# A vision tower on eight cores: division behind the value products in the second attention, the mask of the third on TensorE, layer norms by a scaled identity, and a column of ones in the first attention's values

## The chip, the cores and the metric

The kernel runs on the 8 cores of one Trainium2 chip. Each core takes 2 of the 16 images through the whole network; there is no traffic between the cores. The metric is the device time of the slowest core in microseconds. What follows calls the engines by the profile's names: PE (TensorE; PEld is its weight load), DVE (VectorE), ACT (ScalarE), POOL (GpSimd), SP (SyncE, which issues most DMAs).

## What is computed

An image of 7 x 7 patches is turned into tokens by convolutions; with two class tokens each image has T = 51 tokens of width D = 192. Four blocks follow, each an attention and a feed-forward part, each with a layer norm before it and a residual sum behind it:

```python
h = concat(cls_tok, tokenizer(x))
h = h + rwkv(_layernorm(h))          # norm 0
h = h + ffn(_layernorm(h))           # norm 1
h = h + attention1(_layernorm(h))    # norm 2: 24 softmaxes of 8-wide heads over two key groups each
h = h + experts(_layernorm(h))       # norm 3
h = h + attention2(_layernorm(h))    # norm 4: 12 heads of 64
h = h + soft_experts(_layernorm(h))  # norm 5
h = h + attention3(_layernorm(h))    # norm 6: 12 heads of 16, causal mask
h = h + top2_experts(_layernorm(h))  # norm 7
```

A layer norm is `(x - mean) / sqrt(var + 1e-5)`; an attention is `softmax(q k^T * scale) v`, then a projection. All is float32.

## The kernel before

**Layout.** The two images of a core share the 128 partitions: tokens of image 0 in rows 0 to 50, of image 1 in rows 64 to 114. `h` is token-major, 128 x 192. PSUM is one tensor `ps` of 8 banks of 512 float32. Every engine runs its own hand-written program; semaphores order them. The stages run one after the other, so the time is a chain through all of them.

**Fills.** `stay_warm` (L183) issues products of an idle tile that nobody reads, so that PE has work while it would wait; the table `WARM` (L65) says how many go where. They show as L186.

**Layer norm.** `normalize_dve` (L486) takes statistics and their aggregate (L483, L484), copies the projection's result from PSUM to `h` (L494), and waits for ACT, which makes the square root (L515). Then come the reciprocal (L498), in norm 5 a product with `live` (L500), and two normalizing instructions (L510) into `xn`, one for each half. `layernorm_pe` (L537) transposes each half as it comes (L542, L544). ACT copies the first out of PSUM (L519, L521), DVE the second (L532, L534). Norms 4 and 6, and norm 0, take `h` from SBUF, the others a projection's PSUM bank.

**Attention 1.** `attn_pe` (L763) makes queries and keys, scores (L798, L799), values (L806, L809) and the residual. DVE takes the maxima and subtracts (L1002 to L1015); ACT takes three exponentials (L945). PE transposes the 24 probability tiles, four to a bank (L822), ACT copies all six banks (L948). `weigh_narrow` multiplies values (stationary, 32 columns, of which 8 are in use) with transposed probabilities (moving, 64 columns) (L832). Meanwhile DVE sums the exponentials, inverts the sums, spreads them (L1021 to L1023), PE transposes them (L877), ACT copies them (L952), and DVE multiplies (L1028) into six chunks of 128 rows, which the projection adds (L566).

**Attention 2.** Two halves of six heads: DVE maximum and subtraction (L1046, L1047), ACT exponential (L945), DVE sum, reciprocal, and division of the exponentials (L1051, L1052, L1054), PE transposes behind each (L822), ACT copies. `weigh_wide` (L847) gives the output already transposed, in two banks, copied by DVE (L1058) and ACT (L956); then the projection of six chunks. Beside it POOL splits expert weights into two parts (L1455, L1457).

**Attention 3.** As the second, but DVE adds the causal mask first (L1044), and the division stands behind the value products (L859), in the copy out of PSUM (L1060). That output is token-major, so PE transposes it once more (L911) and ACT copies it (L960).

**Queues.** ACT loads a function table at each change of function; `load_table` (L178) asks for the next one (Sqrt for the norm) as the last work of each stage. SP waits for `resid` before it loads the weights of the next attention (L1661, L1672), and POOL waits for `resid` and `ln_xn` before it clears buffers (L1698, L1709). A float32 product is written as one call and shows as two PE rows; a transpose shows as one.

## Time and profile before

| | us |
|---|---|
| median of 3 runs | 244.14 (243.14 to 244.71) |
| profiled execution | 243.1 |
| its span on core 1, the slowest | 241.3 |
| spans of all cores | 239.0 to 241.3 |
| PE busy | 225.1 (93%) |
| DVE busy | 121.1 (50%) |
| ACT busy | 99.1 (41%) |
| POOL busy | 56.5 (23%) |

The span goes from the first to the last instruction of a core. Busy PE includes the fills (L186), 50.1 us. A row of the timeline gives the start, the length, engine and line, operation, what it writes and reads, and in brackets how long the engine had been idle and who released it; "x12" means that twelve in a row are merged into one line.

### The profile page before, as it was taken

How to read it: one execution, taken by the hardware profiler on the slowest of the kernel's cores; microseconds unless marked ns; L12 is line 12 of the kernel's file. 1: busy time of each engine (PE TensorE's matmuls, PEld its weight loads, DVE VectorE, ACT ScalarE, POOL GpSimd, SP SyncE). 2: the span in 40 equal slices, each digit the busy share in tenths (PEclk: the TensorE clock that was granted, in tenths of full speed). 3: DMA queues.
4: the chain of work that ended last, by engine and by line, in shares of the span. 5: the costliest groups of instructions: out<-in, count | busy, mean ns of one | idle time of the engine just before them, and what ended most of it. 6: DMA issues, size and time to landing. Idle time of an engine off the chain costs nothing.

```text
span 241.3 us, 4644 instructions; the slowest of 8 cores (239.0 to 241.3 us)
## 1 busy us (share of the span) xinstructions
PE 225.1 (93%) x1867; PEld 171.4 (71%) x1867; DVE 121.1 (50%) x340; ACT 99.1 (41%) x195; POOL 56.5 (23%) x76
## 2 busy tenths in 40 slices
PE   7999999799999999999798999989999899999794
PEld 3686658386777899999484656976877567669793
DVE  1867866713694522213536449694343344363633
ACT  2634136273096601004325458765335122572113
POOL 5898940800000400076493000000000010000000
PEclk9999999999889999999999999999999999999999
DMA  4999999995000663699994093000000000000000
GB/s 109 256 257 222 383 314 326 341 334 213 5 0 3 183 234 109 185 268 252 270 275 130 11 279 152 3 0 3 0 0 3 0 3 0 3 0 3 0 3 13
DMA packets 9622, 31.03 MB, mean 129 GB/s; under 512 B 1744, under 2 KB 3100, under 8 KB 9248
## 3 DMA queue, kind: packets, MB, share of 16 engines
q1 hardware_dynamic: 9456, 30.14, 42.7%
q10 hardware_dynamic: 144, 0.59, 0.7%
q8 instruction: 15, 0.25, 0.4%
q14 instruction: 7, 0.06, 0.1%
HBM read 30.64 MB, written 0.08 MB: 127 GB/s over the span
## 4 chain that ended last, share of the span: by engine, by line
PE 74%; DVE 15%; DMA 3%; issue 2%; ACT 2%; SPq 1%; DVEq 0%; ACTq 0%
PE ps L1134 9%; PE ps L186 9%; PE ps L1158 7%; PE ps L1145 5%; PE ps L1375 5%; PE ps L1395 4%; DMA early<-in_pl_w 3%; PE ps L783 3%; PE ps L566 3%; PE ps L1364 2%; DVE early L405 2%; PE ps L1365 2%; PE ps L822 2%; PE ps L778 2%; PE ps L1332 2%
## 5 line engine op out<-in xcount | busy, mean ns | idle before, releaser
L186 PE MATMUL ps<-idle 128*128 128x512 bf16 x191 | 50.1, 393 | 1.3 <-POOL idle L1685 1.3
L186 PEld LDWEIGHTS ps<-idle 128*128 128x128 bf16 x191 | 19.1, 103 | 18.8 <-issue 3.8
L181 ACT ACT_TABLE_LOAD x21 | 26.9, 1283 | 1.1 <-PEq L1913 0.7
L1178 ACT ACTIVATE early<-ps 128x408 f32<-128x408 f32 (+2 forms) x18 | 7.6, 423 | 39.3 <-PE ps L1145 30.3
L1134 PE MATMUL ps<-xm,big_w 128*128 128x102 f32 (+1 forms) x192 | 23.2, 270 | 0.0
L1237 DVE TENSOR_TENSOR ht<-early,ps 128x408 f32<-128x408 f32 (+2 forms) x18 | 8.5, 471 | 28.6 <-ACT early L1178 19.7
L1134 PEld LDWEIGHTS ps<-xm,big_w 128*128 128x128 f32 (+1 forms) x192 | 21.5, 182 | 0.8
L1158 PE MATMUL ps<-big_w,ht 128*128 128x192 f32 (+1 forms) x96 | 18.4, 331 | 1.3 <-DVE ht L1237 1.3
L1711 POOL MEMSET early<- 128x384 f32 x1 | 0.4, 418 | 68.8 <-DVE xn L510 68.8
L1158 PEld LDWEIGHTS ps<-big_w,ht 128*128 128x128 f32 (+1 forms) x96 | 15.3, 190 | 1.6 <-DVE ht L1237 1.5
L387 POOL TENSOR_SCALAR early<-ident,vec 96x96 f32<-96x96 f32 x27 | 14.3, 547 | 3.3 <-DMA ident<-in_ident 3.3
L1457 POOL TENSOR_TENSOR soft_w_low<-big_w,soft_w_high 97x1536 fp32r<-97x1536 f32 x4 | 13.7, 3436 | 0.3
L515 ACT ACTIVATE std<-mv,eps 128x1 f32<-128x1 f32 x9 | 2.6, 294 | 24.3 <-DVE mv L484 24.1
L1455 POOL CAST soft_w_high<-big_w 97x1536 fp32r<-97x1536 f32 x4 | 5.8, 1462 | 27.0 <-DMA big_w<-in_soft_w 23.8
L1364 PE MATMUL ps<-xw,dispatch_high 128*128 128x384 f32 x32 | 11.4, 357 | 0.8 <-issue 0.8
L1145 PE MATMUL ps<-xm,big_w 64*128 64x102 f32 (+1 forms) x192 | 11.9, 270 | 0.0
L1145 PEld LDWEIGHTS ps<-xm,big_w 64*128 64x128 f32 (+1 forms) x192 | 10.5, 178 | 1.7 <-issue 1.6
L1365 PE MATMUL ps<-xw,dispatch_low 128*128 128x384 f32 x32 | 10.8, 338 | 0.0
L1565 DVE TENSOR_TENSOR xw<-ps,xw 64x768 fp32r<-64x768 f32 x8 | 7.6, 955 | 4.7 <-ACT xw L1490 4.6
L405 DVE SCALAR_TENSOR_TENSOR early<-early,vec 96x98 f32<-96x98 f32 x35 | 9.4, 334 | 0.0
L1490 ACT ACTIVATE xw<-ps 64x768 fp32r<-64x768 f32 x8 | 6.4, 803 | 7.2 <-PE ps L1353 7.1
L1395 PEld LDWEIGHTS ps<-big_w,ht 128*128 128x128 f32 x48 | 7.7, 190 | 2.3 <-DVE ht L1576 2.3
(256 smaller groups left out, 421.0 us busy)
## 6 DMA issues: line engine op xcount, KB each, us to landing
big_w<-in_m_up SPq DMA_DIRECT2D x8, 768.0 KB, 19.9
big_w<-in_soft_w SPq DMA_DIRECT2D x8, 576.0 KB
big_w<-in_m_down SPq DMA_DIRECT2D x8, 384.0 KB, 21.5
big_w<-in_m_up SPq DMA_DIRECT2D x8, 288.0 KB, 6.5
attn_w<-in_a_qk SPq DMA_DIRECT2D x1, 1152.0 KB, 7.8
big_w<-in_m_down SPq DMA_DIRECT2D x8, 144.0 KB, 8.2
attn_w<-in_m_shared_up SPq DMA_DIRECT2D x1, 1152.0 KB, 8.1
attn_w<-in_a_qk SPq DMA_DIRECT2D x1, 960.0 KB, 15.8
```

Of the source, the lines that this page charges most:

```text
L181: act.activation(warm[:, c:c + 1], eps[:, :], fn)
L186: pe.matmul(ps[:, bank, :], idle[:, 0:128], idle, start=True, stop=True)
L387: ins = pool.tensor_scalar(diagonal[CONVS.index(name)][:, tap, :], ident[0:DH, 0:DH], w, None, ALU.mult)
L405: ins = v.scalar_tensor_tensor(to, x, w, to, ALU.mult, ALU.add)
L1134: m = pe.matmul(ps[0:rows_, 2 * (e % 2) + w, NT * m4:NT * m4 + NT], up[:, w, rows_ * m4:rows_ * m4 + rows_], tok(xm[:, 0, :])[:, :, 0:T], ...
L1145: m = pe.matmul(ps[0:rows_, 2 * (e % 2) + w, NT * m4:NT * m4 + NT], up[at, 2, rows_ * m4:rows_ * m4 + rows_], tok(xm[at, 1, :])[:, :, 0:T] ...
L1158: m = pe.matmul(ps[:, 4 + e % 2, 0:D], x[:, m4, :], down[:, m4, :], start=m4 == 0, stop=m4 == nc_ - 1)
L1364: pe.matmul(o, dt_hi[b][:, c0:c0 + 128], xw[q % 2][b][:, cols], start=True, stop=False)
L1365: m = pe.matmul(o, dt_lo[b][:, c0:c0 + 128], xw[q % 2][b][:, cols], start=False, stop=True)
L1375: m = pe.matmul(ps[64 * b:64 * b + 64, 6 + part, 0:384], ct[:, 2 * q + sc, TP * b:TP * b + TP], hid[2 * sc + b][:, 384 * part:384 * part + ...
L1395: m = pe.matmul(ps[:, 4, 0:D], ub[:, m6, :], soft_w[q][1][:, m6, :], start=m6 == 0, stop=m6 == 5)
L1457: pool.tensor_tensor(w1_lo[e], soft_w[e][0], w1_hi[e], ALU.subtract).then_inc(SS["w_split"], 1)
```

## The change

In words:

- **Norms.** `xn` only has the mean subtracted, straight from PSUM where a projection stands there; this needs no root. A new tile `scale` is the identity times the reciprocal root of each row (in norm 5 times `live` as well). PE multiplies `xn` with `scale` instead of transposing it by the identity. The copy to `h` moves behind that, and PE waits for it. One fill less in norms 1 to 7.
- **Attention 1.** A ninth column of ones beside each 8-wide value: the value product then gives the row sums. Probabilities are stationary and values moving, the output is token-major, and DVE divides 16 and 8 units in two steps. Two transposes follow, and a projection of two chunks instead of six. DVE copies three of the six transposed banks. Sums, their inverses, spread and transposes are gone.
- **Attention 2.** Exponentials are transposed undivided. PE multiplies 64 columns of ones with the transposed exponentials, giving the sums in two PSUM banks of 384 columns; DVE inverts both and multiplies them in behind the value products. DVE and ACT each copy one transposed bank and one half of the values. The second half of the value projection moves behind the transposes.
- **Attention 3.** PE writes the mask into the four score banks as a product with the identity, and the scores add to it. The value projection moves ahead of that, ACT copies values ahead of the exponentials. The last transposes go to two banks, copied by ACT and DVE.
- **Beside them.** Fewer fills in attentions 2 and 3, two more in attention 1; POOL sets the ones; the first attention's projection weights shrink to two chunks.

The diff, cut to its core:

```diff
-    "norm": (19, 7, 7, 8, 11, 7, 9, 8), "turned": (1, 1, 2, 3, 2, 2, 2, 2),
+    "norm": (19, 6, 6, 7, 10, 6, 8, 7), "turned": (1, 1, 2, 3, 2, 2, 2, 2),
-    "copies": {"a1": 3, "a2": 3, "a3": 5}, "scores": {"a1": (0, 0, 0, 0), "a2": (0, 0, 0, 0), "a3": (0, 3, 0, 1)}, "softmax": {"a1": 4, "a2": 4, "a3": 5},
-    "turn": {"a2": 3, "a3": 3}, "weigh": {"a1": 0, "a2": 0, "a3": 2},
+    "copies": {"a1": 3, "a2": 3, "a3": 0}, "scores": {"a1": (0, 0, 0, 0), "a2": (0, 0, 0, 0), "a3": (0, 0, 0, 0)}, "softmax": {"a1": 4, "a2": 0, "a3": 3},
+    "between": 1, "turn": {"a2": 1, "a3": 1}, "o": 1, "weigh": {"a1": 2, "a2": 0, "a3": 1},
...
             statistics_dve(v, x)
-            if n - 1 in PROJECTIONS:
-                v.tensor_copy(h[:, :], x).then_inc(S["resid"], 1)
-                v.wait_ge(S["ln_stat"], n + 2)
-                v.wait_ge(S["resid"], n)
+            v.wait_ge(S["ln_stat"], n + 2)
+
+            if n not in PACKED:
+                v.tensor_scalar(xn[:, 0:D], x, mv[:, 0:1], None, ALU.subtract).then_inc(S["ln_xn"], 1)
+            else:
+                v.tensor_scalar(xn[:, 0:128], x[:, 0:128], mv[:, 0:1], None, ALU.subtract)
...
             v.wait_ge(S["ln_std"], n + 2)
             link(v.reciprocal(rstd[:, :], std[:, :]))
             if n == SOFT:
-                link(v.tensor_scalar(rstd[:, :], rstd[:, :], live[:, 1:2], None, ALU.mult))
...
+                ins = v.tensor_scalar(scale[:, :], ident[:, :], rstd[:, :], live[:, 1:2], ALU.mult, ALU.mult)
+            else:
+                ins = v.tensor_scalar(scale[:, :], ident[:, :], rstd[:, :], None, ALU.mult)
+            ins.then_inc(S["ln_xn"], 1)
+            if n - 1 in PROJECTIONS:
+                v.tensor_copy(h[:, :], x).then_inc(S["resid"], 1)
+                v.wait_ge(S["resid"], n)
...
+                pe.matmul(o, x, scale[:, :], start=True, stop=True).then_inc(S["ln_tp"], 1)
+            if n:
+                pe.wait_ge(S["resid"], n)
...
+            if c.tag == "a3":
+                value_full().then_inc(c.sems["v_mm"], 1)
+                for g in range(c.groups):
+                    pe.matmul(ps[:, S_BANK + g, 0:c.per * T], ident[:, :],
+                              cmask[:, :].unsqueeze(1).to_broadcast([128, c.per, T]), start=True, stop=False)
...
+            def weigh_tokens(units, bank):
+
+                for u in units:
+                    at = slice(c.take * u, c.take * u + c.take)
+                    for b in range(NB):
+                        m = pe.matmul(ps[64 * b:64 * b + 64, bank, at], c.pt[:, u, 64 * b:64 * b + 64], c.v[:, b, at],
+                                      start=True, stop=True)
+                return m
...
             if c.tag == "a1":
...
+                for t in range(6):
+                    pe.wait_ge(c.sems["exp"], t // 2 + 1)
+                    turn(t)
                 pe.wait_ge(c.sems["v_ev"], 1)
...
+                for g, (by_dve, by_act) in enumerate(((2, 0), (2, 2), (3, 3))):
+                    pe.wait_ge(c.sems["turn_ev_dve"], by_dve)
+                    if by_act:
+                        pe.wait_ge(c.sems["turn_ev"], by_act)
+                    m = weigh_tokens(range(8 * g, 8 * g + 8), PV_BANKS[g])
+                    if g:
+                        m.then_inc(c.sems["pv_mm"], 1)
+                stay_warm(pe, WARM["weigh"][c.tag], 3)
+                for k in range(2):
+                    pe.wait_ge(c.sems["o_ready"], k + 1)
+                    pe.transpose(ps[0:O_ROWS[k], 2 * k, 0:NX], c.o[:, O_FROM[k]:O_FROM[k] + O_ROWS[k]], ident[:, :])\
+                        .then_inc(c.sems["o_mm"], 1)
+                    stay_warm(pe, WARM["o"], 3)
...
+            elif c.tag == "a2":
+                for t in range(2):
+                    pe.wait_ge(c.sems["exp"], t + 1)
+                    turn(t)
+                value_halves().then_inc(c.sems["v_mm"], 1)
+                stay_warm(pe, WARM["turn"][c.tag], 4)
+                for g, name in enumerate(("dve_copied", "turn_ev")):
+                    pe.wait_ge(c.sems[name], 1)
+                    for par in range(2):
+                        at = slice(64 * par, 64 * par + 64)
+                        m = pe.matmul(ps[64 * g:64 * g + 64, 2 + par, 0:384], ones[at, :],
+                                      c.pt[at, 3 * g:3 * g + 3, :].rearrange("p u t -> p (u t)"), start=True, stop=True)
+                m.then_inc(c.sems["pv_mm"], 1)
+                pe.wait_ge(c.sems["v_ev"], 1)
+                pe.wait_ge(c.sems["dve_copied"], 2)
+                weigh_wide().then_inc(c.sems["pv_mm"], 1)
+                residual_pe(pe, "l2_b")
...
+                for k, (u0, n) in enumerate(((0, 16), (16, 8))):
+                    sums = total[:, u0:u0 + n].unsqueeze(2)
+                    weighed = ps[:, PV_BANKS[k + 1], 9 * u0:9 * u0 + 9 * n].rearrange("p (u d) -> p u d", d=9)
+                    v.wait_ge(c.sems["pv_mm"], k + 1)
+                    link(v.reciprocal(sums, weighed[:, :, 8:9]))
...
-                    if c.masked:
-                        causal = cmask[:, :].unsqueeze(1).unsqueeze(2).to_broadcast([128, per_half, c.per, T])
-                        link(v.tensor_tensor(arg, sv, causal, ALU.add))
-                        sv = arg
...
+                if c.tag == "a2":
+                    v.wait_ge(c.sems["turn_mm"], 1)
+                    v.tensor_copy(c.pt[:, 0:3, :].rearrange("p u t -> p (u t)"), ps[:, c.turn_banks[0], 0:384])\
+                        .then_inc(c.sems["dve_copied"], 1)
+                    v.wait_ge(c.sems["v_mm"], 1)
+                    value_half(v.tensor_copy, c, 1).then_inc(c.sems["dve_copied"], 1)
+                    v.wait_ge(c.sems["pv_mm"], 1)
+                    for par in range(2):
+                        link(v.reciprocal(c.inverse[:, par, :], ps[:, 2 + par, 0:384]))
+                    v.wait_ge(c.sems["pv_mm"], 2)
+                    for par in range(2):
+                        v.tensor_tensor(ht[:, par:6:2, :], ps[:, 6 + par, 0:384].rearrange("p (u t) -> p u t", u=3),
+                                        c.inverse[:, par, :].rearrange("p (u t) -> p u t", u=3), ALU.mult)\
+                            .then_inc(c.sems["o_ev"], 1)
+                    return
...
-                    if c.tag == "a2":
-                        v.tensor_tensor(ph[:, at6, :], ph[:, at6, :], total[:, at6].unsqueeze(2).to_broadcast([128, 6, T]),
-                                        ALU.mult).then_inc(c.sems["p_ready"], 1)
```

## Rows read from the trace of the kernel before

**Rows 1.** The page: the chain that ended last, by engine.

```profile
PE 74%; DVE 15%; DMA 3%; issue 2%; ACT 2%; SPq 1%; DVEq 0%; ACTq 0%
```

**Rows 2.** The timeline of norm 3: start us, us, engine, line, operation.

```profile
77.52 0.37 DVE L483 BATCH_NORM_STATS2 stats<-ps 128x6 f32<-128x192 f32 x1 [1.71 <-PE ps L566]
...
78.56 0.16 DVE L498 RECIPROCAL rstd<-std 128x1 f32<-128x1 f32 x1 [0.22 <-ACT std L515]
...
78.76 0.60 DVE L510 TENSOR_SCALAR xn<-h,mv,rstd 128x128 f32<-128x128 f32 x2
...
79.16 0.58 PE L544 MATMUL ps<-ident,xn 128*128 128x128 f32 x2
...
79.78 0.29 DVE L532 COPY xm<-ps 128x128 f32<-128x128 f32 x1 [0.42 <-PE ps L544]
```

**Rows 3.** The timeline of attention 1.

```profile
68.98 1.91 PE L822 MATMUL ps<-ident,early 128*128 128x128 f32 x16
...
74.91 1.28 ACT L181 ACT_TABLE_LOAD   x1
...
76.21 0.20 ACT L181 ACTIVATE warm<-eps 128x1 f32<-128x1 f32 x1
```

**Rows 4.** The timeline of attention 2, to the statistics of norm 5.

```profile
125.65 3.43 POOL L1457 TENSOR_TENSOR soft_w_low<-big_w,soft_w_high 97x1536 fp32r<-97x1536 f32 x1
...
127.70 1.72 DVE L1054 TENSOR_TENSOR early<-early,small 128x306 f32<-128x306 f32 x1
...
130.06 0.48 DVE L1054 TENSOR_TENSOR early<-early,small 128x306 f32<-128x306 f32 x1
...
133.21 0.56 DVE L1058 COPY ht<-ps 128x384 f32<-128x384 f32 x1 [2.67 <-PE ps L847]
...
133.84 2.19 PE L566 MATMUL ps<-attn_w,ht 128*128 128x192 f32 x12
...
136.07 0.37 DVE L483 BATCH_NORM_STATS2 stats<-ps 128x6 f32<-128x192 f32 x1 [2.31 <-PE ps L566]
```

**Rows 5.** The timeline of attention 3, to the statistics of norm 7.

```profile
202.03 0.72 PE L801 MATMUL ps<-early 16*64 16x51 f32 x24
...
202.87 0.48 DVE L1044 TENSOR_TENSOR early<-ps,cmask 128x306 f32<-128x306 f32 x1 [1.96 <-PE ps L801]
...
207.21 0.87 ACT L948 ACTIVATE early<-ps 128x384 f32<-128x384 f32 x2
...
207.84 0.89 PE L859 MATMUL ps<-early 128*64 128x32 f32 x24
...
211.33 0.37 DVE L483 BATCH_NORM_STATS2 stats<-ps 128x6 f32<-128x192 f32 x1 [2.13 <-PE ps L566]
```

**Rows 6.** Groups of reciprocals by shape: busy us, mean ns of one.

```profile
L680 DVE RECIPROCAL split_w<-split_w 96x204 f32<-96x204 f32 x1 | 1.4, 1424 | 0.0
L498 DVE RECIPROCAL rstd<-std 128x1 f32<-128x1 f32 x8 | 1.3, 164 | 2.2 <-ACT std L515 2.2
...
L1022 DVE RECIPROCAL small<-small 128x8 f32<-128x8 f32 x3 | 0.6, 203 | 0.1
```

**Rows 7.** Clock by core; one stretch (granted clock third from last); a wait.

```profile
core 2: 241.2 us, clock 0.986
...
core 6: 239.0 us, clock 1.000
...
66.00:68.00 2.00, 2.00 (x7) 1.43 (x6) 2.00 (x5) 1.53 (x5) 0.00 (x0) 0.50 0.00 0
...
46.33 0.89 PE L566 MATMUL ps<-attn_w,ht 96*128 96x192 f32 x4 [1.51 <-DVE ht L683]
```

**Rows 8.** Passes by line: duration ns min/median/max, first and last start.

```profile
L822 PE MATMUL ps<-ident,early x36: 272/273/328, 69.0 to 206.9; 128*128 128x128 f32 x36
...
L566 PE MATMUL ps<-attn_w,ht x32: 326/326/430, 46.3 to 211.0; 128*128 128x192 f32 x24, 96*128 96x192 f32 x8
...
L859 PE MATMUL ps<-early x24: 214/223/243, 207.8 to 208.5; 128*64 128x32 f32 x24
```

More of the change, by code:

```diff
@@ L117, in vit_tower @@
         xn = sb("xn", 128, 256)
+        scale = sb("scale", 128, 128)
         XT = NX + 4
@@ L144, in vit_tower @@
         xm = sb("xm", 128, 2, NX)
+        ones = sb("ones", 128, 64)
         xt97 = xt_store[:, :, 1:1 + NX]
@@ L499, in normalize_dve @@
             if n == SOFT:
-                link(v.tensor_scalar(rstd[:, :], rstd[:, :], live[:, 1:2], None, ALU.mult))
-            for half in range(2):
-                if n not in PACKED:
-                    cols = slice(half * DH, half * DH + DH)
-                    out, x = xn[:, cols], h[:, cols]
-                elif half == 0:
-                    out, x = xn[:, 0:128], h[:, 0:128]
-                else:
-                    out = xn[:, 128:256].rearrange("p (a n) -> p a n", a=2)
-                    x = h[:, 128:D].unsqueeze(1).to_broadcast([128, 2, 64])
-                v.tensor_scalar(out, x, mv[:, 0:1], rstd[:, :], ALU.subtract, ALU.mult).then_inc(S["ln_xn"], 1)
+                ins = v.tensor_scalar(scale[:, :], ident[:, :], rstd[:, :], live[:, 1:2], ALU.mult, ALU.mult)
[5 more added lines that the diff above has]
+                v.wait_ge(S["resid"], n)
         def normalize_act(act, n, then):
@@ L738, in __init__ @@
                 at += nk * nch * NT
-                width = {"a1": 32 * units, "a2": vw, "a3": 2 * vw}[tag]
+                self.take = {"a1": 9, "a2": 64, "a3": 32}[tag]
+                width = units * self.take
                 self.v = cut(early, at, NB, width)
@@ L772, in operands, with value_halves, value_full @@
                 return ps[:, banks[i], n * (i - i0):n * (i - i0) + n], x, i == i0
+            def value_halves():
+                first = c.tag == "a3"
+                for par in range(2):
+                    rows_ = slice(64 * par, 64 * par + 64)
+                    m = pe.matmul(ps[:, c.v_bank[par], 0:c.vw], xm[rows_, 1, :], c.w_v[rows_, 2, :], start=first,
+                                  stop=not first)
+                return m
+            def value_full():
+                first = c.tag != "a3"
+                for par in range(2):
+                    m = pe.matmul(ps[:, c.v_bank[par], 0:c.vw], xm[:, 0, :], c.w_v[:, par, :], start=first, stop=not first)
+                return m
             for p, pair in enumerate(c.pairs):
@@ L851, in weigh_wide @@
                 return m
-            def weigh_pairs():
-                for u in range(c.units):
-                    if u % c.per_turn == 0:
-                        pe.wait_ge(c.sems["turn_ev"], u // c.per_turn + 1)
-                    for b in range(NB):
-                        m = pe.matmul(ps[64 * b:64 * b + 64, 3, 32 * u:32 * u + 32], c.pt[:, u, 64 * b:64 * b + 64],
-                                      c.v[:, b, 32 * u:32 * u + 32], start=True, stop=True)
+            def weigh_tokens(units, bank):
[4 more added lines that the diff above has]
+                                      start=True, stop=True)
+                return m
@@ L873, in inverse_turned @@
-                def inverse_turned(bank, first, n):
-                    pe.wait_ge(c.sems["inverse"], (first + n) // 2)
-                    pe.wait_ge(c.sems["turn_ev"], c.turn_banks.index(bank) + 1)
-                    for i in range(n):
-                        m = pe.transpose(ps[:, bank, 128 * i:128 * i + 128],
-                                         c.spread[:, first + i, :, :].rearrange("p j d -> p (j d)"), ident[:, :])
-                    m.then_inc(c.sems["inverse_mm"], 1)
-                turn_pair(0)
@@ L973, in turned_out, with value_half @@
                     turns += 1
+        def value_half(copy, c, par, *fn):
+            for b in range(NB):
+                ins = copy(c.v[64 * par:64 * par + 64, b, :], ps[64 * b:64 * b + 64, c.v_bank[par], 0:c.vw], *fn)
+            return ins
         def values_out(copy, c, b, *fn):
```

167 lines of the change are left out of this document (71 added, 96 removed).

## Prediction

> **What bounds the kernel now.** I read the page first: its chain of waits is 74% TensorE and 15% VectorE [rows 1]. TensorE looks busy because idle slots are filled with products that nobody reads; most of what the diff touches is the chain between them. So I then took the timeline of four stretches in order: the third layer norm, and the three attentions, each from its first product to the next norm's first statistics. In each the reader is to see which instruction starts only when another ends. In the norm it is statistics, aggregate, reciprocal, normalize, transpose, copy [rows 2]. In attention 1 it is exponentials, transposes, value products and a projection of twelve passes [rows 3]. In attention 2 TensorE waits for VectorE to divide the exponentials: one division took 1.72 us, its twin 0.48, and the long one ended 0.34 us after a GpSimd pass (125.65 + 3.43 = 129.08) [rows 4]. In attention 3 VectorE adds the mask before each maximum [rows 5]. Last I looked up every reciprocal by its shape [rows 6] and TensorE's clock by core [rows 7].
>
> Two facts price products. A float32 transpose is one pass (16 for 16 tiles), an ordinary float32 product is two (24 for 12 head products) [rows 3, 5]. A pass of 128 columns comes each (1.91 - 0.27)/15 = 0.11 us [rows 3], one of 192 each (2.19 - 0.33)/11 = 0.17 us [rows 4]; the 0.27 and 0.33 are what one pass lasts [rows 8].
>
> **Layer norms (eight).** Before, counted from the statistics' start at 77.52: reciprocal at 1.04, two normalizing instructions from 1.24 to 1.84, transposes at 1.64 and about 1.89, VectorE's copy at 2.26 [rows 2]. After, the two subtractions run while ScalarE makes the root, from 0.62; each is like the copy (0.29), so the reciprocal starts at about 1.02, the scaled identity at 1.22, ends 1.49, products from 1.54. They are four passes where two transposes stood, and both wait for the scale: the last starts at 1.54 + 0.33, the copy 0.37 later, at 2.24. Nearly nothing is gained. Norms 4 and 6, which wait for no copy of h today, lose 0.03 each; norm 5 loses a separate instruction on rstd (0.2) and one of two subtractions, and gains about 0.28. The h copy moves behind the scale and ends near 1.75, before the copy it could delay, so it costs nothing; its signal also starts the next attention's loads about 0.9 us later, which have tens of microseconds. One fill less per norm only uncovers this. I take -0.3 us. If each new VectorE instruction takes the 0.35 of the normalizing ones, +0.9; if the extra passes are free, -0.9.
>
> **Attention 1.** Removed: row sums, the transposed inverses and ten of twelve projection passes. The value product turns round: 24 units x 2 images x 2 passes = 96 passes with 64 stationary columns. The nearest row is attention 3's, (0.89 - 0.22)/23 = 0.029 us [rows 5, 8], so 2.8 us. Its six transposes run 68.98 to about 71.77 as now; the six PSUM copies, now shared by VectorE and ScalarE, stay ahead of the products. These end at 74.56. Then in series: 0.3 to VectorE, reciprocal of 8 sums 0.20, multiply 0.27 (with waits o_ready at 75.4), transpose and fill, ScalarE's copy until 76.07, two passes, statistics at 76.66 instead of 77.52. That is 0.86. But ScalarE may load the Sqrt table only behind its last copy: 1.28 + 0.20 [rows 3] from 76.1 gives 77.6, where the root is wanted at 77.28. The new wait returns 0.27. Net -0.6 us. With 0.037 per pass the stage gains nothing; with 0.026, -1.0.
>
> **Attention 2.** Removed: sums, small reciprocals and both divisions, so transposes start at 127.0 and 127.6, where today they wait for the division that ends at 129.42 [rows 4]. Added: value halves behind them, two PSUM copies on VectorE, a product with ones, and **reciprocals of 384 elements**, twice, in a chain. The half products behind them (four such passes and their start, 0.85) end near 128.8; one fill; eight passes of 384 columns with ones, two at a time in the two row halves (0.34 a pair, twice the 0.17 of 192 columns), give sums at about 130.5. VectorE has finished its value copies (130.0) by then. A reciprocal costs 0.164 us for 1 element, 0.203 for 8, 1.424 for 204: (1.424 - 0.164)/203 = 0.0062 us per element, and 0.0056 from the first two rows [rows 6]. So 0.164 + 383 x 0.0062 = 2.54 us each, 5.1 together with the link between them, ending at about 135.65. The multiply (0.56, as the copy of the same tile [rows 4]) ends at 136.25. TensorE has ended the value products and residual near 132.5 and stands idle until 136.3. The twelve projection passes started at 133.84 before; the second half of the multiply hides behind the first six. So the stage ends 2.4 us later. Bounds: sums at 130.0 and 0.0056 per element give +1.3; sums at 130.9, +2.8. The lower end of all, a reciprocal as fast as a copy, is a rival below.
>
 By the row the pair costs 5.1, by that page of the Trainium skill about 6.7.
>
> **Attention 3.** The value halves and full products (8 passes, 0.8 us) and the mask (4 groups x 2 passes of 153 columns, 0.14 each, 1.1) move ahead of the scores; five fills (1.1) leave. Scores start at 202.9 instead of 202.03. Each half saves the mask addition, 0.48 [rows 5]: the first arguments come about 0.3 later than now, the second 0.2 earlier, at 205.56. ScalarE has copied the values before, so its transposed copies start behind the second exponential, 206.1 instead of 207.21 [rows 5]. The last value pass starts at 207.5, VectorE's multiply at 207.85 against 208.84. Splitting the last copy over two engines and one fill less give a little more: the statistics at 210.15, not 211.33. I take -1.15 us; -0.6 if the mask's passes take 0.2, -1.5 if they take the 0.11 of a transpose.
>
> **The clock.** Core 2 had a mean of 0.986 and 241.2 us, core 6 1.000 and 239.0 [rows 7]. Core 1, the profiled one, stood at 0.50 from 66 to 68 us, behind the small-row score products; a wait of 1.51 us before L566 left the clock at full speed [rows 7]. The new idle of 3.8 us in attention 2 is 2.5 times that and is followed by dense products: twelve passes of 0.17, and the next stage. The cost lies between 0 and 2.2 us (the two cores' difference, the nearest pair of rows). I take 0.6, a quarter of it, since a fall may come in a core that is not last.
>
> **Sum.** -0.3 - 0.6 + 2.4 - 1.15 + 0.6 = +0.95 us. The profiled execution took 243.1 us (span 241.3 and 1.8 around it), so it would be 244.05. The runs' median is 244.14, 1.04 above; with the same difference I predict 245.1. About 1%, 2.4 us, is what a measurement of this kernel can tell from no change.
>
> **Rivals.**
> A, faster: reciprocals of wide rows run at the copy's rate, 0.56 each. For it: the 204-element row is the only wide one, and it had SBUF operands. Against: 6, 8 and 204 elements lie on one line [rows 6]. Attention 2 would then wait for its value products, which end at about 131.9, and its multiply would start 1.3 us ahead of today's copy at 133.21 [rows 4]; without idle no clock loss: -0.3 - 0.6 - 1.3 - 1.15 = -3.35, 240.8 us. It decides below 1.15 us for one reciprocal: there the sum passes -2.4.
> B, slower: the clock falls in the idle stretch on the last core, at the full 2.2, with attention 2 at +2.8: -0.3 - 0.6 + 2.8 - 1.15 + 2.2 = +2.95, 247.1 us. For it: the idle is longer than any in this stretch today. Against: today's one fall on core 1 followed thin products, not idleness.
> C, slower: a reciprocal takes a third more per element than its row, as a longer, PSUM-sourced one might: 3.3 us each, 6.6 together, +1.5 on the sum and a longer idle: 246.6 or more, up to 247.5. Against: all eight-element and 204-element rows. 
>
> **Numbers.** My forecast with D: 0.51. A 0.17, and 0.07 that the gains come at their upper ends while the reciprocals start early (-0.9 - 1.0 + 1.3 - 1.5 = -2.1, 242.0, near the edge). B 0.17. C 0.08. So faster by over 1% 0.24, within 0.51, slower 0.25. The range goes from 241.6 to 247.4: it leaves out most of A and what lies beyond B and C, about 2 in 10. The forecast's own range is 242.5 to 246.5.
>
> **What would show it.** Right: two RECIPROCAL rows with 384 elements near 2.5 us in attention 2, a gap of over 3 us on TensorE before its projection, statistics about 2.4 us later than the stage's start asks for; in attention 3, reduce directly from PSUM; in norm 3, ScalarE's root held by the table load; four passes in each norm and the copy at 2.2 to 2.3 after the statistics' start. Wrong if one reciprocal takes under 1.2 us, if value passes in attention 1 come each 0.037, or if the granted clock stays full on every core after the gap (then the 0.6 goes).

## The result and the profile after

The kernel after took 246.62 us (median of 4 runs, 246.12 to 248.23) against 243.69 us for the kernel before beside it: ratio 1.0109, 95% interval 1.007 to 1.0148. Taken once more later, the same kernel came to 1.0145 (1.0118 to 1.0171; run e5 below). The profiled execution took 246.12 us, its slowest core 244.3. All ratios leave out the few executions in which the cores of a die ran at a lower clock (among them one each of e1, e5 and e6), which the medians count.

Its page gives the chain of waits by engine, then by line:

```profile
PE 72%; DVE 18%; DMA 3%; issue 3%; ACT 2%; SPq 1%; DVEq 0%; ACTq 0%
PE ps L1171 9%; PE ps L1195 7%; PE ps L188 7%; PE ps L1182 5%; PE ps L1412 5%; PE ps L1432 4%; DMA early<-in_pl_w 3%; PE ps L571 3%; PE ps L803 3%; PE ps L1401 2%; DVE early L1082 2%; DVE early L407 2%; PE ps L548 2%; PE ps L1402 2%; PE ps L864 2%
```

DVE rose from 15% to 18% [rows 1], and L1082 is a new name in it: the reciprocals. The timeline of attention 2 on core 3:

```profile
128.00 0.88 PE L904 MATMUL ps<-early,ones 64*64 64x384 f32 x8
...
128.95 5.15 DVE L1082 RECIPROCAL early<-ps 128x384 f32<-128x384 f32 x2
...
129.06 1.44 PE L853 MATMUL ps<-early 64*64 64x64 f32 x48 [0.19 <-DVE early L1003]
...
134.14 1.02 DVE L1085 TENSOR_TENSOR ht<-ps,early 128x384 f32<-128x384 f32 x2
...
134.75 3.04 PE L571 MATMUL ps<-attn_w,ht 128*128 128x192 f32 x12 [3.39 <-DVE ht L1085]
...
137.82 0.37 DVE L485 BATCH_NORM_STATS2 stats<-ps 128x6 f32<-128x192 f32 x1 [2.66 <-PE ps L571]
```

The value products end at 130.5, the multiply can't start before 134.14, TensorE waits 3.39 us, and then its twelve passes take 3.04 us where they took 2.19 [rows 4]. The windows of the same core say why (the stretch, its length, PE's busy time and instructions, granted clock, DMA share, GB/s):

```profile
132.00:134.00 2.00, 0.00 (x0) 1.00 0.00 0
134.00:136.00 2.00, 1.25 (x8) 1.00 0.00 0
136.00:138.00 2.00, 2.00 (x7) 0.50 0.00 0
138.00:140.00 2.00, 2.00 (x9) 0.65 0.00 0
```

The clock fell behind the gap on every core: each has a window at 0.50 to 0.54, and 0.50 is the lower of its two levels.

To see where the rest went I cut each core's span at the first instruction of the nine norms (the statistics, L483 before and L485 after), from the timelines of VectorE. These are the eight norms of the blocks and one ahead of them, in the tokenizer's part; norm 0 is the second of the nine. The table has the shortest and the longest of eight cores, in us; the shortest are the cores at full clock. The one exception is 13.73 in the first row: seven cores show 13.89 to 13.91, and the eighth had spent 0.28 us more just ahead.

| from norm to norm | before | after | after, norms as before (e3) | only attentions 1 and 3 (e9) |
|---|---|---|---|---|
| 0 to 1 | 13.66, 13.70 | 13.73, 13.91 | 13.66, 13.69 | 13.68, 13.69 |
| 1 to 2 | 7.56, 7.57 | 7.61, 7.62 | 7.56, 7.57 | 7.56, 7.57 |
| 2 to 3 (attention 1) | 22.35, 24.00 | 21.42, 23.09 | 21.19, 23.51 | 21.19, 23.34 |
| 3 to 4 | 38.06, 39.08 | 38.28, 39.11 | 38.06, 38.56 | 38.10, 39.31 |
| 4 to 5 (attention 2) | 19.47, 19.49 | 22.60, 23.78 | 22.29, 23.33 | 19.57, 19.59 |
| 5 to 6 | 59.92, 59.97 | 59.79, 60.22 | 59.92, 60.26 | 59.94, 59.97 |
| 6 to 7 (attention 3) | 15.28, 15.30 | 13.96, 13.96 | 13.83, 13.84 | 13.83, 13.84 |
| 7 to the end | 29.97, 30.14 | 30.18, 30.38 | 29.95, 30.12 | 29.94, 30.10 |

Attention 2 loses 3.1 to 4.3 us, attentions 1 and 3 gain 0.9 and 1.3, and the norms cost in nearly every row. Norm 3 after, on core 3:

```profile
76.93 0.37 DVE L485 BATCH_NORM_STATS2 stats<-ps 128x6 f32<-128x192 f32 x1 [1.52 <-PE ps L571]
...
77.49 0.20 ACT L183 ACTIVATE warm<-eps 128x1 f32<-128x1 f32 x1
77.55 0.35 DVE L500 TENSOR_SCALAR xn<-ps,mv 128x128 f32<-128x128 f32 x1
77.60 0.28 ACT L518 ACTIVATE std<-mv,eps 128x1 f32<-128x1 f32 x1
77.81 0.34 DVE L501 TENSOR_SCALAR xn<-ps,mv 128x128 f32<-128x128 f32 x1
78.07 0.15 DVE L505 RECIPROCAL rstd<-std 128x1 f32<-128x1 f32 x1
78.26 0.29 DVE L509 TENSOR_SCALAR scale<-ident,rstd 128x128 f32<-128x128 f32 x1
...
78.60 0.71 PE L548 MATMUL ps<-scale,xn 128*128 128x128 f32 x4 [0.20 <-DVE scale L509]
...
79.42 0.29 DVE L535 COPY xm<-ps 128x128 f32<-128x128 f32 x1 [0.61 <-PE ps L548]
```

Against [rows 2], counted from the statistics' start: the reciprocal at 1.14 (was 1.04), the products at 1.67 (1.64), VectorE's copy at 2.49 (2.26).

### The profile page after: what moved, and what is told of

Its sections match the earlier page's. It is cut to its first block, busy times and chain, and to the rows that moved or that the text cites. A ratio compares the mean times of both kernels' runs of the same rounds, so it can differ in the third digit from the quotient of the medians.

```text
span 244.3 us, 4613 instructions; the slowest of 8 cores (242.1 to 244.3 us)
## 1 busy us (share of the span) xinstructions
PE 222.4 (91%) x1849; PEld 173.6 (71%) x1865; DVE 121.9 (50%) x338; ACT 95.5 (39%) x188; POOL 55.2 (23%) x77
## 3 DMA queue, kind: packets, MB, share of 16 engines
q1 hardware_dynamic: 9456, 30.14, 42.9%
## 4 chain that ended last, share of the span: by engine, by line
PE 72%; DVE 18%; DMA 3%; issue 3%; ACT 2%; SPq 1%; DVEq 0%; ACTq 0%
PE ps L1171 9%; PE ps L1195 7%; PE ps L188 7%; PE ps L1182 5%; PE ps L1412 5%; PE ps L1432 4%; DMA early<-in_pl_w 3%; PE ps L571 3%; PE ps L803 3%; PE ps L1401 2%; DVE early L1082 2%; DVE early L407 2%; PE ps L548 2%; PE ps L1402 2%; PE ps L864 2%
## 5 line engine op out<-in xcount | busy, mean ns | idle before, releaser
L188 PE MATMUL ps<-idle 128*128 128x512 bf16 x153 | 42.0, 400 | 2.6 <-POOL idle L1722 1.3
L188 PEld LDWEIGHTS ps<-idle 128*128 128x128 bf16 x169 | 17.0, 103 | 17.0 <-issue 4.5
L389 POOL TENSOR_SCALAR early<-ident,vec 96x96 f32<-96x96 f32 x27 | 14.3, 545 | 3.4 <-DMA ident<-in_ident 3.4
L571 PE MATMUL ps<-attn_w,ht 128*128 128x192 f32 (+1 forms) x24 | 6.9, 444 | 5.3 <-DVE ht L1085 3.4
L571 PEld LDWEIGHTS ps<-attn_w,ht 128*128 128x128 f32 (+1 forms) x24 | 5.6, 261 | 6.6 <-DVE ht L1085 3.7
```

What stands on the lines that cost most here:

```text
L188: pe.matmul(ps[:, bank, :], idle[:, 0:128], idle, start=True, stop=True)
L389: ins = pool.tensor_scalar(diagonal[CONVS.index(name)][:, tap, :], ident[0:DH, 0:DH], w, None, ALU.mult)
L571: m = pe.matmul(ps[:, bank, 0:D], lhs, w, start=False, stop=c == len(chunks) - 1)
```

## The experiments

Each run is the kernel after with the edit shown, unless it says otherwise. Ratios are to the kernel before on the same chip.

**e1: attention 2 as before.** Its functions' lines in attention 2 and the fills taken back:

```diff
-                    for par in range(2):
-                        link(v.reciprocal(c.inverse[:, par, :], ps[:, 2 + par, 0:384]))
...
+                        v.tensor_tensor(ph[:, at6, :], ph[:, at6, :], total[:, at6].unsqueeze(2).to_broadcast([128, 6, T]),
+                                        ALU.mult).then_inc(c.sems["p_ready"], 1)
...
```

> Attention 2 as in the kernel before, all the rest as in the kernel after. Theory: the loss sits in attention 2 alone (19.5 us from the statistics of norm 4 to those of norm 5 before, 22.6 to 23.8 after), as two reciprocals of 2.56 us on the path, and TensorE's clock falls in the gap they leave. Then that stretch is 19.5 again and the whole is 3.1 to 4.3 us shorter than after: 242.3 to 243.5, or 0.3 to 1.0 us below the kernel before, with attention 3 keeping 1.3 us of gain and attention 1 about 0.9, less what the norms cost. Rival 1, the loss is spread and the norms carry half of it: 244 to 245. Rival 2, the gains in attentions 1 and 3 are worth their full 2.2 us and the norms cost nothing: 241.5 to 242.

242.99 us, ratio 0.9972 (0.9943 to 1.0001). From norm 4 to norm 5 it took 19.70 to 19.72 us on all cores, 0.2 above the 19.5 expected. The theory holds in the whole: without attention 2's part the change is no loss.

**e2: sixteen fills in the gap.**

```diff
-"weigh": {"a1": 2, "a2": 0, "a3": 1},
+"weigh": {"a1": 2, "a2": 16, "a3": 1},
```

> As the kernel after, with 16 filling products on TensorE ahead of attention 2's value products, so that the engine does not stand still while VectorE takes the reciprocals. Nothing is taken from VectorE's path. Theory, the clock: the granted clock stays near 1.0 in the 8 us behind the gap where it was 0.50 to 0.66, the 12 passes of the output projection take 2.2 us instead of 3.0 and the norm behind them less too: 0.8 to 2.0 us shorter than after, 244.6 to 245.8. Rival, the clock is a bystander or the fills come too early in the gap to hold it: within 0.3 us of after. Rival, the fills delay the value products: longer than after by up to 0.9 us.

244.93 us, ratio 1.0061 (1.0035 to 1.0086). Core 7:

```profile
131.56 3.62 PE L188 MATMUL ps<-idle 128*128 128x512 bf16 x16
134.50 1.02 DVE L1085 TENSOR_TENSOR ht<-ps,early 128x384 f32<-128x384 f32 x2
135.11 1.92 PEld L571 LDWEIGHTS ps<-attn_w,ht 128*128 128x128 f32 x12 [0.43 <-DVE ht L1085]
135.11 2.06 PE L571 MATMUL ps<-attn_w,ht 128*128 128x192 f32 x11
```

The stretch is 21.78 to 21.80 us on all eight cores, against 22.60 to 23.78: the clock alone cost 0.8 to 2.0 us in it. The next stretch, 5 to 6, is 59.78 to 59.82 us on all cores, where three cores of after show 60.14 to 60.22: up to 0.4 more. VectorE's path, untouched, is 21.79 - 19.70 (e1) = 2.1 us longer than in the old attention 2. (The expectation puts the fills ahead of the value products. They stand behind them, ahead of the projection, where the gap is, so its last rival was not put to the test.)

**e3: norms as before.** normalize_dve, layernorm_pe and the "norm" fills taken back.

```diff
-                pe.matmul(o, x, scale[:, :], start=True, stop=True).then_inc(S["ln_tp"], 1)
+                    m = pe.transpose(ps[:, 6 + half, 0:NX], xn[:, 128 * half:128 * half + 128], ident[:, :])
...
```

> The norms with one subtraction, one two-sided product path and no diagonal, as in the kernel before; the three attentions as after. Theory: seven norms of the new kind cost 0.06 to 0.22 us each more than the old ones, by the stretches between statistics, so this is 0.5 to 0.8 us shorter than after: 245.8 to 246.1. Rival, my prediction's own term: the new norms gain 0.3 us, so this comes out 0.3 longer than after, 246.9. Rival, the norms are neutral: 246.6.

245.93 us, ratio 1.0119 (1.0069 to 1.0169): by the whole time inconclusive. The table decides it. At full clock seven stretches are each 0.05 to 0.23 us shorter than after, and one, 5 to 6, is 0.13 longer. In order: 0.21 (13.90 after, less 13.69), 0.05, 0.23, 0.19 (38.29, which most cores show after, less 38.10, which four show in e3), 0.12 (19.70 of e1 less 19.58 of e9, since the clock blurs it here), -0.13, 0.13 and 0.2 make 1.0 us that the new norms cost. The whole of e3 hides it because attention 1 spreads over 2.3 us with the clock (below). Two other pairs differ in the norms alone, and their ratios agree with 1.0 us: 0.9972 (e1) against 0.9929 (e9), and 0.9916 (e4) against 0.9865 (e6), 1.0 and 1.2 us, though in each pair the intervals overlap.

**e4: the reciprocals on 12 elements, then spread.** The sums come from VectorE, and TensorE spreads the inverses:

```diff
+                    for half, at6 in enumerate(heads):
+                        v.wait_ge(c.sems["exp"], half + 1)
+                        link(v.tensor_reduce(total[:, at6], ph[:, at6, :], AX.X, ALU.add))
+                    v.reciprocal(total[:, 0:12], total[:, 0:12]).then_inc(c.sems["dve_copied"], 1)
...
-                        link(v.reciprocal(c.inverse[:, par, :], ps[:, 2 + par, 0:384]))
...
+                            m = pe.matmul(ps[64 * g:64 * g + 64, 2 + par, 128 * u:128 * u + 128],
+                                          sums[:, g, u, par:par + 1].to_broadcast([128, 64]), ident[:, :],
...
+                    act.activation(c.inverse[:, par, :], ps[:, 2 + par, 0:384], ACT.Copy).then_inc(c.sems["v_ev"], 1)
```

> Attention 2 divides behind the value products as in the kernel after, but the sums come from VectorE (two reductions of the exponentials, about 0.46 us each), one reciprocal takes 12 elements per partition (about 0.2 us) instead of two of 384 (5.1 us), and twelve small products with the identity spread the inverses over the partitions, which ScalarE copies to SBUF. Theory, the elements that the reciprocals go over are the whole loss: the stretch from norm 4 to norm 5 falls from 22.6 to 23.8 us to 18.3 to 19.5, TensorE's clock does not fall there, and the whole is 3.3 to 5.5 us shorter than after, 241.2 to 243.3. Rival, dividing behind the products costs in itself (the sums' product, its waits and the two multiplications of 384 elements): no more than 1.5 us shorter than after, 245 or more.

241.67 us, ratio 0.9916 (0.9879 to 0.9953). Timeline of attention 2, core 1:

```profile
125.80 0.23 DVE L1084 RECIPROCAL small<-small 128x12 f32<-128x12 f32 x1
...
126.89 1.53 PE L905 MATMUL ps<-ident,small 128*64 128x128 f32 x24
...
128.35 1.44 PE L853 MATMUL ps<-early 64*64 64x64 f32 x48
128.47 0.87 ACT L987 ACTIVATE early<-ps 128x384 f32<-128x384 f32 x2 [0.80 <-PE ps L905]
...
129.84 1.02 DVE L1093 TENSOR_TENSOR ht<-ps,early 128x384 f32<-128x384 f32 x2 [2.03 <-PE ps L853]
...
130.48 2.19 PE L571 MATMUL ps<-attn_w,ht 128*128 128x192 f32 x12
```

One reciprocal of 0.23 us stands for 5.15, the projection is back at 2.19 us, and the stretch is 18.60 us on all cores: 1.1 shorter than e1's. So this form of dividing behind the products beats the old one, and inverting 384 spread elements was the loss. Where the 1.1 us come from is not shown. The old form's first division takes 1.72 us beside a GpSimd pass and its twin 0.48 [rows 4], in e1 as well; that difference alone, 1.24 us, is more than the gain, and no run kept the division and moved the pass.

**e5: the kernel after once more**, as a mark.

> The kernel after once more, unchanged, on the chip and beside the runs of the kernel with old norms and compact division. Every theory expects the ratio to the kernel before that it had, 1.007 to 1.015; it is the mark against which the norms' share is told, since the kernel with the norms as before came to 1.0119 (0.3 us below after by its median, but not by its ratio) while its stretches between statistics add up to 0.6 us less than after's.

247.14 us, ratio 1.0145 (1.0118 to 1.0171), at the upper end of what was expected. Attention 2: 22.61 to 23.78 us, as the first time.

**e6: e4 with the norms of e3.**

> Two edits together: attention 2 with one reciprocal of 12 elements and twelve spreading products, and the norms as in the kernel before. Theory: the edits add up, since they lie one behind the other on the path: attention 2 at 18.6 us less the norm's 0.2 to 0.3, the other norms 0.06 to 0.23 each, so 0.6 to 0.8 us below the compact kernel with new norms: 240.9 to 241.1, ratio to before 0.986 to 0.989. Rival, the stretches' differences do not reach the end (the path before the last stage waits for weights and absorbs them): the compact kernel's 241.7, ratio 0.9916.

240.54 us, ratio 0.9865 (0.984 to 0.9889), the shortest of all; attention 2 18.47 to 18.48 us, the other stretches as in e3. The edits add up.

**e7 and e8: what is in a reciprocal.** The division is left incomplete as the expectations say.

```diff
-                        link(v.reciprocal(c.inverse[:, par, :], ps[:, 2 + par, 0:384]))
+                        link(v.tensor_copy(c.inverse[:, par, :], ps[:, 2 + par, 0:384]))
```

```diff
-                        link(v.reciprocal(c.inverse[:, par, :], ps[:, 2 + par, 0:384]))
+                        link(v.reciprocal(c.inverse[:, par, 0:192], ps[:, 2 + par, 0:192]))
...
```

> As the kernel after, with the two reciprocals of 128x384 replaced by copies of the same shape from the same PSUM banks to the same tile; the division's inverse is left out, so the output of attention 2 is not the reference's. Theory, the price is the reciprocal's own arithmetic and not the size, the banks or the waits: each copy takes 0.48 to 0.56 us, the multiplications start when the value products end (3.65 us earlier), the clock stays full: the stretch from norm 4 to norm 5 is 18.1 us. Rival, reading 384 columns from those banks is what costs, or the value products are held up: the stretch stays above 20 us.

> As the kernel after, with reciprocals of 192 instead of 384 elements per partition; the inverses of the rest are left out (the multiplications read the first 128 of them three times), so the output of attention 2 is not the reference's. Theory, the cost is linear in the elements, about 6.6 ns each with next to nothing fixed: 1.28 us each, the stretch from norm 4 to norm 5 is 19.2 us if the clock holds in a gap that is 2.6 us shorter. Rival, a fixed cost dominates: 2 us or more each, stretch above 20.5.

Line L1082 (durations in ns min/median/max) with copies, with halves, and after:

```profile
L1082 DVE COPY early<-ps x2: 558/558/558, 127.4 to 128.0; 128x384 f32<-128x384 f32 x2
```

```profile
L1082 DVE RECIPROCAL early<-ps x2: 1358/1358/1358, 128.6 to 130.0; 128x192 f32<-128x192 f32 x2
```

```profile
L1082 DVE RECIPROCAL early<-ps x2: 2558/2558/2558, 129.8 to 132.4; 128x384 f32<-128x384 f32 x2
```

The same shape from the same banks takes 558 ns as a copy and 2558 as a reciprocal; half the elements take 1358. So a reciprocal costs (2558 - 1358)/192 = 6.25 ns per element and 158 ns besides. The stretches were 18.27 to 18.29 and 19.38 to 19.39 us (241.18 and 242.17 us in one run each), 0.2 above the two forecasts; e8's "next to nothing fixed" missed the 158 ns. In e8 the projection still waits 0.99 us for the multiply, and the clock stays full on all eight cores.

**e9: attentions 1 and 3 alone** (attention 2 of e1, norms of e3).

> Only the changes of attentions 1 and 3; attention 2 and the norms as in the kernel before. By the stretches measured so far: attention 1 with norm 2 at 21.2 us where it was 22.35 at full clock, attention 3 with norm 6 at 13.83 where it was 15.29, all other stretches as before (attention 2 at 19.5). Theory, the gains are real and reach the end, 1.15 + 1.45 = 2.6 us: 241.3 to 241.7, ratio 0.988 to 0.992; TensorE's clock in attention 1, which falls on some cores in every kernel so far, may take some of it. Rival, my prediction's terms, -0.6 for attention 1 (the root held 0.27 by the table load) and -1.15: 242.4, ratio 0.993. The same run tells what the compact division brings by itself, since the kernel with compact division and old norms (ratio 0.9865) differs from this one in attention 2 alone.

242.26 us, ratio 0.9929 (0.9903 to 0.9955). By the stretches the theory holds to a hundredth (21.19, 13.83); by the whole it gives the rival's number. Both are true: on three of the eight cores attention 1 took 22.7 to 23.3 us with the clock down and the stretch behind it 38.9 to 39.3 instead of 38.1, and such a core ends last. Spans go from 236.3 to 240.9. Against e6 (0.9865), which differs in attention 2 alone, the compact division brings 19.58 - 18.47 = 1.1 us by the stretch.

**e10: attention 3's mask back on VectorE.**

```diff
-                for g in range(c.groups):
-                    pe.matmul(ps[:, S_BANK + g, 0:c.per * T], ident[:, :],
-                              cmask[:, :].unsqueeze(1).to_broadcast([128, c.per, T]), start=True, stop=False)
...
+                        link(v.tensor_tensor(arg, sv, causal, ALU.add))
...
```

> As the kernel after, with attention 3's mask added on VectorE ahead of each maximum as in the kernel before, and its eight mask passes gone from TensorE. Theory, by the rows of after: the passes take 1.23 us, of which only 0.64 lie on the path (ScalarE's copy of the queries ends 0.2 us before they would let the scores start), and the two additions put 1.0 us back between the first maximum and the second argument: the stretch from norm 6 to norm 7 goes from 13.96 to 14.3 or 14.4 us, so the mask is 0.4 of attention 3's 1.45 us gain and the rest is the order of the value products and the split of copies. Rival, the mask is the whole gain: 15.0 or more. Rival, the mask's passes cost what they save: 13.9 to 14.0.

One run, 252.42 us, against 243.47 for before. From norm 6 to norm 7: 14.14 and 14.15 us on two cores, but 16.07 to 16.81 on six. All three expectations failed: the two cores lie between the theory (14.3 or 14.4) and the last rival (13.9 to 14.0), and the six are over 15.0, but not because the mask is the whole gain. On core 1, a row of the timeline and the windows:

```profile
211.15 0.55 PE L839 MATMUL ps<-ident,early 128*128 128x128 f32 x3 [1.09 <-ACT early L963]
```

```profile
210.00:212.00 2.00, 0.83 (x5) 1.00 0.00 0
212.00:214.00 2.00, 1.44 (x8) 0.57 0.00 0
214.00:216.00 2.00, 2.00 (x26) 0.50 0.04 8
216.00:218.00 2.00, 1.62 (x6) 0.50 0.00 0
218.00:220.00 2.00, 2.00 (x7) 0.50 0.00 0
```

The additions leave TensorE's products idle for 1.09 us (its weight loads for 1.57), and the clock falls and stays at 0.50 into the next stage.

**e11: e10 with five more fills in that gap.**

```diff
-"softmax": {"a1": 4, "a2": 0, "a3": 3},
+"softmax": {"a1": 4, "a2": 0, "a3": 8},
```

> As the kernel with attention 3's mask on VectorE, with eight instead of three filling products on TensorE behind the scores, in the stretch where that run left the engine idle for 1.57 us (busy 0.77 to 0.83 of 2 us) and where the granted clock then stood at 0.50 for 8 us on six of eight cores. The five added fills take 1.1 us and lie in that idle time. Theory, the mask's place costs 0.2 us by itself (14.15 against 13.96 us from norm 6 to norm 7 at full clock) and the rest of that run's loss, 2 to 4 us, was the clock falling after idle time: with the fills the stretch is 14.15 us on all cores and the whole is within 0.3 us of the kernel after plus 0.2, 246.4 to 247.6. Rival, the clock falls for another reason (VectorE's additions, or the thin score products ahead): the stretch stays at 16 to 16.8 us on most cores and the whole near 252.

247.39 us, ratio 1.0152 (1.0127 to 1.0176), attention 3 at 14.14 to 14.15 us on all eight cores, as the theory had it. Core 1 again:

```profile
208.00:210.00 2.00, 1.81 (x9) 1.00 0.00 0
210.00:212.00 2.00, 1.54 (x28) 1.00 0.03 8
212.00:214.00 2.00, 1.62 (x14) 1.00 0.00 0
```

So the mask's move to TensorE brings 0.18 us; the other 1.3 of attention 3's 1.45 come from the rest of its change (value products ahead of the scores, transposed copies behind the exponentials, the split copy), which I did not take apart. What attention 3 lost in e10 beyond 0.18 was the clock.

**e12: e6 with a fill behind each of three groups of attention 1's score products.**

```diff
-"scores": {"a1": (0, 0, 0, 0),
+"scores": {"a1": (1, 1, 1, 0),
```

> As the kernel with compact division and old norms, with one filling product behind each of the first three groups of attention 1's score products. These are the products whose stationary operand has 8 rows, and behind them the granted clock stands at 0.50 to 0.9 for 4 to 6 us on most cores, in every kernel so far, although TensorE shows no idle time there: the stretch from norm 2 to norm 3 is 21.2 us on three cores and 21.9 to 23.6 on the other five. Theory, the thin products count as little activity and wide ones among them hold the clock: 21.2 plus at most 0.6 us for the fills on all cores, and a whole that is 0.3 to 1 us shorter than 240.5. Rival, the fills do not hold the clock: 21.8 to 24.2, and the whole 0.3 to 0.6 us longer.

246.46 us, ratio 1.0098 (1.0062 to 1.0134), 6 us worse than e6 and worse than the rival said: attention 1 took 24.97 to 27.78 us on all cores. Core 0:

```profile
64.00:66.00 2.00, 2.00 (x33) 1.00 0.04 8
66.00:68.00 2.00, 2.00 (x22) 0.88 0.00 0
68.00:70.00 2.00, 2.00 (x8) 0.50 0.00 0
70.00:72.00 2.00, 2.00 (x8) 0.50 0.00 0
72.00:74.00 2.00, 2.00 (x8) 0.50 0.00 0
74.00:76.00 2.00, 2.00 (x19) 0.91 0.00 0
```

TensorE shows as busy throughout and the clock falls all the same, behind score products whose stationary operand has 8 rows. But not all of the loss is the clock. On the same core, the first score product and the first product behind the scores:

```profile
62.35 0.40 PE L820 MATMUL ps<-early 8*64 8x102 f32 x4
...
67.58 1.65 PE L786 MATMUL ps<-attn_w,xm 128*128 128x192 f32 x4
```

The scores take 5.23 us, the first 3.65 of them at a granted clock of 1.00, where e6's core 1 at full clock has 64.92 - 62.30 = 2.62. The three fills, expected to cost at most 0.6 us together, cost 2.6. With them alone the stretch would be about 23.8 us, an estimate from these rows; the 1.2 to 4.0 us beyond are left for the clock. So the run does not test its theory on equal terms, and why the clock falls there stays open.

## Why the prediction was right or wrong

246.62 lies in the range (241.6 to 247.4), 1.5 us above the forecast of 245.1 and just past its own range (242.5 to 246.5). I gave 0.51 to a change within 1%; the two ratios, 1.0109 and 1.0145, are both over that bound, so slower by over 1%, to which I gave 0.25, is nearer the truth. The change itself was three times the forecast, +2.9 us against +0.95. That the number still fell into the range owes something to luck: the range is wide, the terms' errors partly cancel, and the kernel before came out 0.45 us shorter beside this result than the 244.14 that I started from. Term by term, at full clock:

| term | predicted | measured |
|---|---|---|
| norms | -0.3 (bounds -0.9, +0.9) | +1.0 (e3, e9, e1) |
| attention 1 | -0.6 (gross -0.86) | -1.16 (22.35 to 21.19) |
| attention 2 | +2.4 (+1.3, +2.8) | +2.2 (21.79 - 0.12 - 19.48) |
| attention 3 | -1.15 (-0.6, -1.5) | -1.45 (15.29 to 13.83) |
| clock behind the gap | +0.6 (0, 2.2) | +1.1 to +2.4 (stretches 4 to 5 and 5 to 6, against e2) |
| sum | +0.95 | +1.7 to +3.0 |

**Right: the reciprocals.** 2.54 us each was forecast, 2.56 measured, on the line of [rows 6]; TensorE waited 3.39 us where I said 3.8, and the projection started 134.75 - 115.22 = 19.53 us behind norm 4's statistics on core 3, where 136.3 on core 1 had meant 19.7 (its norm 4 began at 116.60). Rival A falls (it needed under 1.15 us), and so does rival C (3.3 us each), although 246.62 is just the number that C gave.
**Wrong: the norms.** They were to gain 0.3 us and cost 1.0. Two steps failed. The first was "each is like the copy (0.29)". A subtraction that reads PSUM took 0.34 to 0.35 us, and there are two in norms 2, 3 and 7, so in norm 3 the reciprocal starts at 1.14 and not at 1.02, and the products at 1.67, not 1.54. The second was "the last starts at 1.54 + 0.33, the copy 0.37 later", 0.70 us from the first product to VectorE's copy: in norm 3 it took 0.82. Norm 4, whose source is SBUF, shows the two apart; before on core 1, where it began at 116.60, and after on core 3, where it began at 115.22:

```profile
118.14 0.58 PE L544 MATMUL ps<-ident,xn 128*128 128x128 f32 x2 [1.42 <-DVE xn L510]
...
118.76 0.29 DVE L532 COPY xm<-ps 128x128 f32<-128x128 f32 x1 [0.42 <-PE ps L544]
```

```profile
115.83 0.29 DVE L500 TENSOR_SCALAR xn<-h,mv 128x128 f32<-128x128 f32 x1
...
116.76 0.71 PE L548 MATMUL ps<-scale,xn 128*128 128x128 f32 x4 [0.62 <-DVE scale L509]
...
117.51 0.29 DVE L535 COPY xm<-ps 128x128 f32<-128x128 f32 x1 [0.81 <-PE ps L548]
```

There the subtraction took the 0.29 that I said and the products start at 1.54 in both kernels; yet the copy comes at 2.29 instead of 2.16, and the stretch is 0.12 us longer. In norm 3 the products start only 0.03 us later than before (1.67 against 1.64) and the copy 0.23 later. So by these rows most of what the new norms cost lies between the first product and the copy, where four passes stand in place of two: 0.62 us before, 0.75 to 0.82 after. No run takes this step out alone. Norms 0 and 1, for which I had no term of their own, add 0.26 of the 1.0 us, and norm 5, where a separate instruction on rstd goes, gained 0.13 and not 0.28. Rival D, +1.2 on the sum, is what happened to this term by its number; its cause, every new VectorE instruction at 0.35, holds for the subtractions from PSUM and not for the scaled identity (0.29).

**Wrong in size: the clock.** The step was to take a quarter of 2.2 us "since a fall may come in a core that is not last". The fall came on all eight cores, since all have the same gap; the slowest, core 6, lost 1.99 us in the stretch and 0.34 behind it. That is rival B's mechanism, with attention 2 lower than B had it. The gap does not bring the fall every time: of the five runs with both wide reciprocals and no fills in the gap (after, e3, e5, e10, e11), one core of 40, core 7 of e11, kept its clock at 1.00 behind the same 3.39 us and took 21.79.

**Attention 1.** The value passes came each (2.97 - 0.20)/95 = 0.029 us as forecast. The new wait, "returns 0.27", did not: the root started 0.67 us behind the statistics (0.61 in norm 4), only 0.06 late. ScalarE's last copy ended 0.75 us ahead of the statistics instead of 0.59, the root did not wait for the warming instruction's whole 0.20, and the second subtraction held the reciprocal back until 1.14 anyway, as in norm 2, whose root started at 0.61. So -0.6 should have been -0.86 or more; it was -1.16. The last 0.3 is in the traces: I took the start of the transposes, 68.98, from core 1, whose clock was down just there (norm 2 began at 54.83, so 14.15 us behind it). The transposes at full clock, before on core 4 (norm 2 at 55.06) and in e3 on core 5 (norm 2 at 55.90):

```profile
68.48 2.28 PE L822 MATMUL ps<-ident,early 128*128 128x128 f32 x16 [0.69 <-ACT early L945]
```

```profile
69.32 2.84 PE L839 MATMUL ps<-ident,early 128*128 128x128 f32 x24 [0.70 <-ACT early L963]
```

They start 13.42 us behind norm 2 in both kernels. From their end to norm 3 e3 takes 4.93 us, and I had 76.66 - 71.77 = 4.89. Their end, 16.26, is 0.68 us earlier than my 16.94, while core 1's whole stretch before was only 0.34 longer than at full clock (22.69 against 22.35): the difference, 0.34, is the last 0.3.

**Attention 3.** Mask passes: (1.23 - 0.29)/7 = 0.134 us, forecast 0.14. The maximum now reads PSUM directly. The gain was 0.3 larger than forecast. In e9, at full clock, half of that lies ahead of VectorE's multiply (11.67 us behind norm 6, forecast 11.81) and half behind it.

On core 6, the slowest, the sum is 2.9 us, as much as between the medians (246.62 and 243.69). That it closes so well is partly chance. Two things stand in no term and differ by 1.3 to 1.8 us between the cores of one run: the clock in attention 1 (22.35 to 24.00 us before, 21.42 to 23.09 after), and the stretch ahead of the first norm, 30.8 to 32.1 us before and 31.2 to 33.0 after, which was not looked into.

## What to carry to other kernels

Divide where there are few elements: an operation that costs 6.25 ns per element belongs ahead of the spreading, not behind it (0.23 us for 12, 5.15 for two of 384). When a part moves off TensorE, look at the gap it leaves, and price the clock for every core that has that gap; fills in it gave back 0.8 to 2.0 us of the stretch in e2, and 1.9 to 2.7 on six cores in e11 against e10. Put them into an idle gap, not between other products: in e12 three of them cost 2.6 us. Take times for a forecast from a core at full clock. And when a run's whole time says nothing, cut the cores' spans at fixed marks: at full clock the stretches repeat to 0.02 us where the whole moves by 2.

## What was not expected of the hardware

- Under an identical program the cores differ: behind the same idle 1.09 us of e10 (1.08 on others) the granted clock went to 0.50 on six cores and stayed at 1.00 on two, behind 0.99 us of e8 it stayed up on all eight, and behind the 3.39 us of after and its like it fell on 39 of 40; with fills in e10's gap attention 3 ran at full clock on all eight.
- The clock also falls while TensorE shows as busy throughout (e12, 0.50 for 6 us behind products with 8-row stationary operands), and it falls in attention 1 of every kernel here, on other cores each time.
- A subtraction of 128 x 128 elements took 0.34 to 0.35 us from PSUM and 0.28 to 0.29 from SBUF, a copy from PSUM 0.29.
- Twelve products with one column repeated 64 times as the stationary operand (two passes each, 24 in 1.53 us, so (1.53 - 0.27)/23 = 0.055 us apart) spread 12 numbers per token over 64 rows each, at half of the 0.11 us between the passes of [rows 3].
